# One PSUM wait per half tile in the projection loops of a two-layer macaron transformer

## The edit

In eight projection loops the first matmul of a block waits for the eviction of the block that last used the same half, kept in a dictionary by `pw`, and no longer for the last eviction issued. In four of them `pw` counts on from one output chunk to the next, which with 4 blocks a chunk gives the same halves as before. In the MoE the wait for the second gate broadcast (`bs1`) moves from the matmuls to the first eviction of each expert. In the scan, `sevac` becomes one mark for each state tile. No operation on data is added or removed.

The diff, cut to its core. The V projection and the two token and feature projections of the linear attention are changed like the Q/K projection, the three output projections like the one shown:

```diff
 # attn_l0: Q/K projection of a head pair
+                            qk_ev = {0: Sdv.c, 1: Sdv.c}
                             for (dst, col0) in ((Qp, 0), (Kp, DC * 128)):
                                 for w in range(4):
                                     pw = w % 2
                                     for dc in range(DC):
                                         wmm = [qk_tag,
-                                               (Sdv, Sdv.c)] if dc == 0 else ()
+                                               (Sdv, qk_ev[pw])] \
+                                            if dc == 0 else ()
...
                                        wait=[(Spe, Spe.c)], inc=Sdv)
+                                    qk_ev[pw] = Sdv.c
 # moe_l1: experts
+                            ev_by = {0: Sdv.c, 1: Sdv.c}
                             for hc in range(DC):
                                 for qb in range(4):
-                                    pw = qb % 2
+                                    pw = (hc * 4 + qb) % 2
...
-                                            wmm = [ew_tag, bs1,
-                                                   (Sdv, Sdv.c)]
+                                            wmm = [ew_tag,
+                                                   (Sdv, ev_by[pw])]
...
+                                    w0 = [(Spe, Spe.c)]
+                                    if hc == 0 and qb == 0:
+                                        w0.append(bs1)
                                     if ei == 0:
                                         tt("vector", dst,
                                            eps[:, pw * 512:(pw + 1) * 512],
                                            sbc[:, qb * 512:(qb + 1) * 512],
-                                           ALU.mult, wait=[(Spe, Spe.c)],
-                                           inc=Sdv)
+                                           ALU.mult, wait=w0, inc=Sdv)
...
                                         tt("vector", dst, dst, etmp[:, :],
                                            ALU.add, inc=Sdv)
+                                    ev_by[pw] = Sdv.c
 # moe_l1: output projection
+                        ev_by = {0: Sdv.c, 1: Sdv.c}
                         for dc in range(DC):
                             for qb in range(4):
-                                pw = qb % 2
+                                pw = (dc * 4 + qb) % 2
...
-                                        wmm = [ow_tag, (Sdv, Sdv.c)]
+                                        wmm = [ow_tag, (Sdv, ev_by[pw])]
...
                                    ALU.add, wait=[(Spe, Spe.c)], inc=Sdv)
+                                ev_by[pw] = Sdv.c
 # attn_l1: scan
-                    sevac = Sdv.c
+                    sevac_lc = {lc: Sdv.c for lc in range(KVC)}
...
-                                       wait=[(Sdv, sevac)]
-                                       if (jc == 0 and lc == 0) else (),
+                                       wait=[(Sdv, sevac_lc[lc])]
+                                       if jc == 0 else (),
...
-                               wait=[(Sdv, sevac)] if lc == 0 else (),
+                               wait=[(Sdv, sevac_lc[lc])],
...
-                            sevac = Sdv.c
+                                sevac_lc[lc] = Sdv.c
```

More of the change, by code:

```diff
@@ L795, in attn_l0 @@
                                                 F32) as vps:
-                                ev_tag = Sdv.c
+                                ev_by = {0: Sdv.c, 1: Sdv.c}
                                 for ti in range(NT):
@@ L802, in attn_l0 @@
                                             wmm = [wv_tag,
-                                                   (Sdv, ev_tag)]
+                                                   (Sdv, ev_by[pw])]
                                             if ti == 0 and vh == 0:
@@ L1084, in attn_l0 @@
                                     if ec == 0:
-                                        wmm = [wo_tag, (Sdv, Sdv.c)]
+                                        wmm = [wo_tag, (Sdv, ev_by[pw])]
                                         if first:
@@ L1331, in proj_fm @@
                             first = True
+                            pev = {0: Sdv.c, 1: Sdv.c}
                             for kc in range(KVC):
                                 for w in range(4):
-                                    pw = w % 2
+                                    pw = (kc * 4 + w) % 2
                                     for dc in range(DC):
@@ L1337, in proj_fm @@
                                         if dc == 0:
-                                            wmm = [wt, (Sdv, Sdv.c)]
+                                            wmm = [wt, (Sdv, pev[pw])]
                                             if first:
@@ L1355, in proj_fm @@
                                        wait=[(Spe, Spe.c)], inc=Sdv)
+                                    pev[pw] = Sdv.c
                     def proj_tok(w_in, dst):
```

## The computation

```python
# x: (8, 2048, 1024)
# layer 0
x = x + 0.5 * ffn0(layernorm(x))     # quantised linear, depthwise conv, silu, quantised linear
x = x + attn0(layernorm(x))          # 16 heads of 64; out = softmax(q k^T / 8) v, then @ W_o.T + b_o
x = x + 0.5 * ffn0(layernorm(x))
# layer 1
x = x + 0.5 * moe1(layernorm(x))
x = x + attn1(layernorm(x))
x = x + 0.5 * moe1(layernorm(x))

def attn1(x):                        # linear attention, KV = 512
    q, k, v = x @ Wq.T, x @ Wk.T, x @ Wv.T
    # scan over tokens t:  y_t = M q_t ;  M = M + v_t k_t^T
    return y @ Wo.T

def moe1(x):
    p = softmax(x @ gate_W.T)                        # 8 experts
    cnt[e] = how many tokens' choices name e         # choices are 0 or 1: (p > 0.3)
    scale = cnt * p                                  # so only experts 0 and 1 count
    final = sum over e of scale[:, e] * (x @ expert_W[e].T)
    return final @ out_W.T
```

## Where the time went without the edit

| | before |
|---|---|
| median of 3 runs | 7414.67 us (7404.74 to 7416.53) |
| the profiled execution | 7405.21 us, span 7403.4 us |
| spans of the 8 cores | 7377.5 to 7403.4 us |
| mean granted TensorE clock, by core | 0.715 to 0.719 |
| TensorE matmul busy | 3317.4 us (45%) |
| VectorE busy | 2715.4 us (37%) |
| ScalarE busy | 1666.6 us (23%) |
| chain that ended last | DVE 26%, PE 24%, ACT 19%, DMA 18%, issue 10% |

### Profiler output for the unedited kernel

The page is one execution under the profiler, slowest core; times in us unless marked ns, Lnnn a source line. Parts: engine busy times, 40 slices in busy tenths (PEclk is TensorE's granted clock), DMA queues, the critical chain, the costliest instruction groups (busy, mean ns, idle before and its releaser), DMA issues.

```text
span 7403.4 us, 54205 instructions; the slowest of 8 cores (7377.5 to 7403.4 us)
## 1 busy us (share of the span) xinstructions
PE 3317.4 (45%) x13238; PEld 1239.2 (17%) x13238; DVE 2715.4 (37%) x4227; ACT 1666.6 (23%) x2416; POOL 491.5 (7%) x828
## 2 busy tenths in 40 slices
PE   1004455544445555555555415655443442434344
PEld 0001122211111111111111102222111110121011
DVE  4257655555112212221222265556551222143121
ACT  3201021120055465446545001211200000000000
POOL 1322201000000000000000000000000000000000
PEclk7556678777766766676677857877776886855688
DMA  4433312211100000000000011222111001000101
GB/s 147 125 102 91 97 57 80 69 49 55 12 6 5 9 5 5 9 6 8 5 6 5 13 37 57 69 74 69 46 60 23 12 12 23 12 3 14 23 12 57
DMA packets 142956, 290.62 MB, mean 39 GB/s; under 512 B 35106, under 2 KB 42306, under 8 KB 138050
## 3 DMA queue, kind: packets, MB, share of 16 engines
q0 software_dynamic: 129088, 240.38, 12.5%
q1 hardware_dynamic: 13572, 46.77, 2.0%
HBM read 229.01 MB, written 17.25 MB: 33 GB/s over the span
## 4 chain that ended last, share of the span: by engine, by line
DVE 26%; PE 24%; ACT 19%; DMA 18%; issue 10%; DVEq 1%; ACTq 1%; POOLq 0%; POOL 0%; SPq 0%
ACT aE L243 14%; PE Ops L199 4%; PE meps L199 3%; DVE yconv L219 3%; DVE t1tmp L219 3%; DMA slg<-wq2s 3%; DVE aden L237 3%; PE Hps L199 3%; ACT atmp L243 2%; PE aqkps L199 2%; DMA w1sl<-w1h 2%; PE mops L199 2%; ACT ysilu L243 2%; DVE x_sb L205 2%; DVE am2p L232 2%
## 5 line engine op out<-in xcount | busy, mean ns | idle before, releaser
L199 PE MATMUL Hps<-xsc,slg 128*128 128x512 bf16 (+1 forms) x3584 | 694.6, 346 | 746.0 <-ACT ysilu L243 426.7
L243 ACT ACTIVATE aE<-aA 128x1024 bf16<-128x1024 f32 x512 | 524.3, 1024 | 456.7 <-PE aA L199 355.3
L243 ACT ACTIVATE aE<-asps 128x1024 bf16<-128x1024 f32 x512 | 524.4, 1024 | 244.3 <-PE asps L199 185.9
L199 PE MATMUL Ops<-xsc,slg 128*128 128x512 bf16 x2048 | 480.7, 389 | 155.1 <-DVE xsc L205 105.7
L243 ACT ACTIVATE atmp<-Hps,cbsb,cwsb 128x512 f32<-128x512 f32 x256 | 199.0, 777 | 1455.7 <-DVE hlsv L227 1392.7
L199 PE MATMUL aA<-aKp,aQp 64*128 64x512 bf16 x1024 | 389.2, 579 | 284.1 <-ACT aE L243 254.5
L199 PEld LDWEIGHTS Hps<-xsc,slg 128*128 128x128 bf16 x3584 | 291.3, 110 | 1150.9 <-issue 1018.7
L243 ACT ACTIVATE ln_scr<-x_sb 128x2048 bf16<-128x2048 f32 x48 | 91.7, 1910 | 1567.5 <-DVE x_sb L205 867.4
L199 PE MATMUL meps<-mxln,mew 128*128 128x512 bf16 x1024 | 253.2, 392 | 323.9 <-DVE mh L205 150.5
L199 PE MATMUL asps<-aQ,aK 65*128 65x512 bf16 x1024 | 335.3, 414 | 106.6 <-DMA aQ<-rowbuf 106.6
L219 DVE SCALAR_TENSOR_TENSOR t1tmp<-Hps,cwsb,atmp 128x511 f32<-128x511 f32 (+1 forms) x512 | 247.7, 484 | 349.6 <-ACT atmp L243 322.6
(11 more groups left out here) (183 smaller groups left out, 3870.6 us busy)
## 6 DMA issues: line engine op xcount, KB each, us to landing
slg<-wq1s POOLq DMA_DIRECT2D x128, 512.0 KB, 3.7
slg<-wq2s POOLq DMA_DIRECT2D x128, 512.0 KB, 3.7
w1sl<-w1h POOLq DMA_DIRECT2D x128, 256.0 KB, 3.0
w2sl<-w2h POOLq DMA_DIRECT2D x128, 256.0 KB, 3.2
x_sb<-x SPq DMA_DIRECT2D x8, 1024.0 KB, 4.9
out<-x_sb SPq DMA_DIRECT2D x8, 1024.0 KB, 3.9
ln_rbc<-rowbuf SPq DMA_DIRECT2D x6, 1024.0 KB
ln_mrbc<-rowbuf SPq DMA_DIRECT2D x6, 1024.0 KB
```

The costliest lines, as they stand in the source:

```text
L199: tp=tile_position: e.matmul(o, l, r, start=a, stop=b, tile_position=tp),
L243: s=scale, a=accum: e.activation(o, i, f, bias=b, scale=s, accum_out=a),
```

## A guess before measuring

The prediction took the alternation of TensorE and VectorE as the limit where the change acts. Stage savings summed to 481 us, less 20 for slow-clock starts and semaphore steps, giving 6955 us, range 6890 to 7060.

## Measured

Run time went down by 6.7%.

| | before | after |
|---|---|---|
| median of 10 runs | 7405.60 us (7398.51 to 7421.82) | 6902.86 us (6890.32 to 6985.43) |
| ratio, 95% interval | | 0.9333 (0.9306 to 0.9360) |
| the profiled execution | 7405.21 us | 6971.87 us |
| spans of the 8 cores | 7377.5 to 7403.4 us | 6901.7 to 6970.2 us |
| mean granted clock, by core | 0.715 to 0.719 | 0.692 to 0.703 |

The kernel is 503 us faster, 6.7%.

A forecast was written before the change was run, and what follows sets the result against it.

The forecast's parts named there:

- expert 1: MoE projection loop: a block falls from 3.36 us to TensorE's 1.73, saving 104 us over 64 blocks.
- the linear attention's output: Its output projection stays at the low clock (0.50); four matmuls need 1.7 us instead of 2.84 a block, saving 35 us.
- the deduction: 20 us taken off the summed savings of 481 us for slow-clock starts and semaphore steps.
- expert 0: MoE projection loop of 32 blocks: falls from 96 to about 60 us, saving 72 us in two layers.
- the MoE output: MoE output projection, of the same shape as expert 0: saves 72 us.
- the attention output: Output projection of the attention: saves 36 us.
- The Q/K projections: Attention projections: 7 of 8 blocks per head pair overlap, 56 x 1.1, saving 62 us.
- V, feature and token projections: Projection loops of 32 blocks each at about 3.1 us: save some 33 us each, 100 in all.
- The scan: Gains nothing: VectorE issues the mask product after all state updates, and TensorE needs that product first.
- The moved broadcast wait: In the MoE: gains nothing, as the weight load already waits for the broadcast.
- The way to slower: Denser stages granted only 1.2 GHz: about 350 blocks lose some 0.4 us, ending near 7540 us; slower had chance 0.03.

## Review

### Why the prediction was right

- **Main cause: the eviction of a block left the path between two blocks.** Before, the first matmul of each block waited for the last eviction issued, that of the block just finished, so TensorE (1.89 us in expert 1 of the MoE) and VectorE took turns, and the two halves of the PSUM tile were of no use. Waiting for the eviction one block older lets TensorE fill one half while VectorE empties the other. In expert 1 a block went from 3.36 to 1.73 us, as forecast, with TensorE's matmuls in one piece of 58.37 us. With a second VectorE operation of 0.69 us on 128 blocks the kernel before took 105 us more; in the changed kernel the stages with the same operation took 13 us more. With the MoE loops alone changed the kernel saved 236 of 503 us. The Trainium skill, PSUM — Partial Sum Buffer, "Summary: rules for kernel authors", says that a read of PSUM while a matmul runs should target a different bank, with semaphores kept by bank. The change does that: a half is 512 columns of 4 bytes, one bank by that page, and in expert 1 every eviction now runs beside matmuls. What a read of the same bank would do, no run here shows.
- **Size.** I forecast 6955 us: 481 us summed over the stages, less 20 for slow starts and semaphore steps, from the 7414.67 us on record. The measured 6902.86 us lies 52 us below that, near the lower end of the range (6890). About 20 us of the 52 are the linear attention's output, 20 the deduction, and 9 the base (7405.60 us over ten runs). The sum over the stages was 511 us in an execution with an unlowered clock. Expert 1 saved 101 (forecast 104), expert 0 71 (72), the MoE output 68 (72), the attention output 37 (36).
- **The mis-sized term: the output of the linear attention, 35 us forecast, 55 measured.** I took the low clock (0.50) as given and counted four matmuls of 0.43 us a block. The low clock was a result of the stage's own gaps, 0.94 us of idle time in each block of 2.8 us. With this loop alone changed the granted clock went from 0.50 to 0.95 and the stage from 90 to 34 us (core 4), the scan ahead of it being the same as before. Why a pause of 0.94 us after four matmuls went with 0.50, and one of 0.95 us after eight with 0.98, the runs do not separate. At the higher clock the stage does not go at TensorE's pace of 0.86 us a block but at 0.98: a half cannot be filled again before it has been filled, evicted and handed back, 1.97 us for two blocks.
- **Smaller misses.** The deduction of 20 us was not needed: leaving the linear attention's output aside, the stages saved 456 us against 446 forecast. The Q/K projections saved 69 (62) and the V, feature and token projections 108 (100).
- **What gains nothing, right.** The scan keeps its length, 165.1 to 163.1 us, and before its products with the state TensorE still waits for VectorE's mask product, 99.0 us in 16 times before and 99.6 after. The scan's marks were not tried alone. The moved broadcast wait gains nothing either: TensorE waits for the weights of expert 0 99.1 us before and 97.9 after, and with the MoE loops alone changed and this wait left on the matmuls the MoE stages took 351 us, as in the changed kernel.
- **The way to slower did not come, a milder one did.** I named the 1.2 GHz level for the denser stages as the way to a slower kernel. They were not held at that level, but a granted clock of 0.81, which I had not foreseen, came on some cores and in some executions and stretches a block from 1.73 to 2.1 us. On the slowest core of the profiled execution of 6971.87 us the stages took 984 us, against 931 us in the execution with an unlowered clock: 53 of the 72 us between their spans.

### What to carry to other kernels

A double buffer works only if each half has a mark of its own: a wait for "the last operation issued" on the consuming engine turns two halves into one, and the trace shows it as a producer idle after every block until the eviction of that same block. When such gaps go, price the stage anew at the higher clock, because the gaps may be what kept it low. Then compare three times, not two: TensorE's work on a block, VectorE's work on a block, and half the round of one half, semaphore steps included. While the engines take turns a block is one such round, so the trace before already shows it at that clock: 3.36 / 2 = 1.68 us fitted beneath TensorE's 1.73 us, while with the added operation 3.63 / 2 = 1.81 us did not, and the block took 1.81 us.

### What the runs showed of the hardware

In some executions the granted clock took a value between the two levels, 0.81, during dense matmuls, and it came to pairs of cores. It does not need the change: with the MoE loops alone changed, cores 4 and 5 had 0.81 from 1415 to 1460 us, in a feed-forward layer that no edit touches, where core 4 had 1.00 in the profiled execution of the kernel before. In that execution no projection matmul on any core took between 0.40 and 0.56 us. In the profiled execution of the changed kernel nine in ten matmuls of the V projection on cores 2, 3, 6 and 7, and nine in ten of the token projections on cores 0, 1, 4 and 5, took about 0.435 us, where 0.379 is usual. The token projections on cores 5 and 3, duration in ns, min/median/max:

```profile
L199 PE MATMUL ltps<-lw,lxln x256: 435/437/631, 6111.7 to 6213.0; 128*128 128x512 bf16 x128
```

```profile
L199 PE MATMUL ltps<-lw,lxln x256: 379/379/631, 6066.9 to 6156.6; 128*128 128x512 bf16 x128
```

Six microseconds within the MoE's output in the same execution, four cores of one die:

```profile
core 0: us, PE busy (x) PEld busy (x) DVE busy (x) ACT busy (x) POOL busy (x), PEclk, DMA share, GB/s
5790.00:5796.00 6.00, 6.00 (x25) 2.50 (x23) 2.00 (x3) 0.00 (x0) 0.00 (x0) 0.81 0.00 0
...
core 1: us, PE busy (x) PEld busy (x) DVE busy (x) ACT busy (x) POOL busy (x), PEclk, DMA share, GB/s
5790.00:5796.00 6.00, 6.00 (x24) 2.50 (x23) 2.07 (x3) 0.00 (x0) 0.00 (x0) 0.81 0.00 0
...
core 2: us, PE busy (x) PEld busy (x) DVE busy (x) ACT busy (x) POOL busy (x), PEclk, DMA share, GB/s
5790.00:5796.00 6.00, 5.95 (x29) 2.70 (x28) 2.71 (x4) 0.00 (x0) 0.00 (x0) 1.00 0.00 0
...
core 3: us, PE busy (x) PEld busy (x) DVE busy (x) ACT busy (x) POOL busy (x), PEclk, DMA share, GB/s
5790.00:5796.00 6.00, 6.00 (x30) 2.71 (x28) 2.09 (x4) 0.00 (x0) 0.00 (x0) 1.00 0.00 0
```

All four run matmuls with hardly a pause; two are granted 0.81 and issue 24 or 25 in that time, two 1.00 and issue 29 or 30. The Trainium skill, TensorE: Matmul & The Clock Gate, "Seeing it yourself", describes a peak-current limiter that takes a whole die to 13/16 of the clock once three of its cores run dense matmuls; 13/16 is 0.81. The figure agrees with these rows; that the whole die goes down does not, nor that it always does: in a later execution of the same kernel every core kept the full clock in these stages, but for their first microseconds. What decides which cores and which executions is left open.
